# Banded attention: the mask of the maximum's scores moves from a VectorE instruction to TensorE products

## The diff under test

Before the score products, TensorE writes the mask of both heads into the whole bank, by a product of the identity and `mask_q`; the score products then add to it. VectorE takes the maxima of both heads of a bank, negated, in one plain reduction over a view of three dimensions, where it used a custom instruction for each head that adds the mask, reduces, and leaves its result in an accumulator that a second instruction reads.

```diff
@@ def scores(n, k, qt):   # TensorE
                 first = 0 if qt else WIN
+                for pr in range(2):
+                    pe.wait_ge(red_done, n * 2 * STEPS + 2 * qt + pr + 1)
+                    pe.matmul(sc[pr][:, :], env.ident16[:, :], mask_q[:, :], start=True, stop=True)
                 for h in range(2):
                     for pr in range(2):
-                        if h == 0:
-                            pe.wait_ge(red_done, n * 2 * STEPS + 2 * qt + pr + 1)
                         rows = slice(HALF * pr, HALF * pr + MAXROW)
                         mm = pe.matmul(sc[pr][:, h * BAND + first:(h + 1) * BAND], qs[k][rows, h, qt * P:(qt + 1) * P],
-                                       ks[k][rows, h, qt * P - WIN + first:(qt + 1) * P], start=True, stop=True)
+                                       ks[k][rows, h, qt * P - WIN + first:(qt + 1) * P], start=False, stop=True,
+                                       skip_group_check=True)
                         if h == 1:
                             mm.then_inc(sc_done, 1)
@@ def reduce_tile(n, k, qt, beside=None):   # VectorE
                 for pr in range(2):
                     dve.wait_ge(sc_done, n * 2 * STEPS + 2 * qt + pr + 1)
-                    for h in range(2):
-                        j = 2 * pr + h
-                        scores = sc[pr][:, h * BAND + first:(h + 1) * BAND]
-                        ins = dve.tensor_tensor_reduce(scores, scores, mask_q[:, first:BAND], -1.0, -BARRED, ALU.add, ALU.min,
-                                                       accum_out=m1[k][:, j, qt:qt + 1])
-                    ins.then_inc(red_done, 1)
+                    dve.tensor_reduce(m1[k][:, 2 * pr:2 * pr + 2, qt], sc[pr][:, :].rearrange(
+                        "p (h c) -> p h c", h=2)[:, :, first:], AX.X, ALU.max, negate=True).then_inc(red_done, 1)
                     if beside and pr == 0:
                         next(beside, None)
```

## What the kernel has to compute

```python
x = x + _L0_attn_b_ref(_layernorm(x), ...)      # between the two calls of the mixture of experts

q = (x @ Wq + bq).reshape(b, s, H, HD).transpose(0, 2, 1, 3)
k = (x @ Wk + bk).reshape(b, s, H, HD).transpose(0, 2, 1, 3)
v = (x @ Wv + bv).reshape(b, s, H, HD).transpose(0, 2, 1, 3)
scores = jnp.einsum('bhid,bhjd->bhij', q, k) * SCALE
valid = (j <= i) & (j >= i - W + 1)              # W = 32
scores = jnp.where(valid, scores, -jnp.inf)
attn = jax.nn.softmax(scores, axis=-1)
out = jnp.einsum('bhij,bhjd->bhid', attn, v)
```

## Baseline

| what | value |
|---|---|
| median of 3 runs | 1196.72 us (1190.46 to 1198.45) |
| the profiled execution's own time | 1196.98 us |
| its span | 1195.2 us |
| TensorE busy in the span | 1070.7 us (90%) |
| VectorE busy in the span | 957.0 us (80%) |
| ScalarE busy in the span | 689.4 us (58%) |
| first and last `sc` product start | 745.7 and 890.9 us |

### Its profile

The page is one execution under the profiler, slowest core; times in us unless marked ns, Lnnn a source line. Parts: engine busy times, 40 slices in busy tenths (PEclk is TensorE's granted clock), DMA queues, the critical chain, the costliest instruction groups (busy, mean ns, idle before and its releaser), DMA issues. The chain is left out here.

```text
span 1195.2 us, 18649 instructions
## 1 busy us (share of the span) xinstructions
PE 1070.7 (90%) x6278; PEld 427.4 (36%) x6278; DVE 957.0 (80%) x2204; ACT 689.4 (58%) x1051; POOL 421.5 (35%) x352
## 2 busy tenths in 40 slices
PE   5596999999999998999999998677888999999998
PEld 4121222222222334544444443233434544444443
DVE  8599999999998766789887876775775779877775
ACT  2101777787786784566666665254445566666665
POOL 4002253252000012556555555000011565556554
PEclk8555999999998998999999999597987999999999
DMA  8321022022010105657676794013204667677672
GB/s 312 75 53 28 1 77 76 3 75 77 25 29 1 41 2 146 165 151 188 177 184 161 186 208 103 28 42 96 83 15 97 157 161 180 169 194 209 186 181 67
DMA packets 72183, 131.62 MB, mean 110 GB/s; under 512 B 12680, under 2 KB 47624, under 8 KB 72088
## 3 DMA queue, kind: packets, MB, share of 16 engines
q1 hardware_dynamic: 69600, 122.50, 40.1%
q10 hardware_dynamic: 2488, 7.93, 1.9%
HBM read 115.08 MB, written 14.91 MB: 109 GB/s over the span
## 5 line engine op out<-in xcount | busy, mean ns | idle before, releaser
L374 DVE TENSOR_REDUCE Aatt_mx<-Aatt_sc 128x1 f32<-128x512 f32 x512 | 317.8, 684 | 29.1 <-PE Aatt_sc L222 28.7
L325 ACT ACTIVATE Aatt_prob<-Aatt_st 128x1024 f32<-128x1024 f32 x256 | 247.7, 1022 | 81.7 <-PE Aatt_st L231 81.1
L222 PE MATMUL Aatt_sc<-ks,qs 48*128 48x512 bf16 x512 | 173.4, 434 | 41.9 <-DVE Aatt_mx L374 19.8
L1856 POOL TENSOR_TENSOR M1ex_low<-M1ex_hid,M1ex_high 128x512 f16<-128x512 f32 x132 | 152.9, 1158 | 136.0 <-ACT M1ex_high L1755 71.6
L1856 POOL TENSOR_TENSOR M2ex_low<-M2ex_hid,M2ex_high 128x512 f16<-128x512 f32 x132 | 152.9, 1158 | 131.4 <-PE M2ex_acc L1711 73.4
L1749 ACT ACTIVATE M2ex_sil<-M2ex_ring,unscale 128x512 f32<-128x512 f32 x132 | 90.7, 687 | 93.4 <-PE M2ex_ring L1694 93.2
L242 PE MATMUL Aatt_pv<-Aatt_prob,vg 128*32 128x512 f32 x1024 | 143.2, 633 | 0.6 <-ACT Aatt_prob L325 0.6
L1749 ACT ACTIVATE M1ex_sil<-M1ex_ring,unscale 128x512 f32<-128x512 f32 x132 | 90.7, 687 | 90.0 <-PE M1ex_ring L1694 89.5
L1793 DVE SCALAR_TENSOR_TENSOR M2ex_ring<-M2ex_ring,unscale,M2ex_sil 128x512 f32<-128x512 f32 x132 | 99.9, 757 | 41.4 <-ACT M2ex_sil L1749 38.0
L1793 DVE SCALAR_TENSOR_TENSOR M1ex_ring<-M1ex_ring,unscale,M1ex_sil 128x512 f32<-128x512 f32 x132 | 99.9, 757 | 36.8 <-ACT M1ex_sil L1749 33.5
L222 PEld LDWEIGHTS Aatt_sc<-ks,qs 48*128 48x128 bf16 x512 | 37.4, 95 | 241.3 <-DVE Aatt_mx L374 215.6
(11 more groups left out here) (420 smaller groups left out, 1830.3 us busy)
## 6 DMA issues: line engine op xcount, KB each, us to landing
M1ex_cb<-comb SPq DMA_DIRECT2D x130, 256.0 KB, 4.3
M2ex_cb<-comb SPq DMA_DIRECT2D x130, 256.0 KB, 4.2
M_wt<-wsplit SPq DMA_DIRECT2D x132, 192.0 KB, 4.1
wsplit<-split_cut SPq DMA_DIRECT2D x9, 704.0 KB, 4.5
qs<-stack SPq DMA_DIRECT2D x32, 96.0 KB
ks<-stack SPq DMA_DIRECT2D x30, 96.0 KB
split_raw<-in_wg_dram ACTq DMA_DIRECT2D x3, 704.0 KB, 8.2
split_raw<-in_wu_dram ACTq DMA_DIRECT2D x3, 704.0 KB, 12.4
```

The lines of the kernel that those rows point to most:

```text
L222: pe.matmul(sc_bank(k, i)[:, :], qs[k][rows, jp, qt * P:(qt + 1) * P], ks[k][rows, jp, h * CH:(h + 1) * CH], start=True, stop=True).then_i ...
L325: act.activation(prob[e % 4][:, :, :].rearrange("p a c -> p (a c)"), st[pr][:, :, :].rearrange("p a c -> p (a c)"), ACT.Exp, scale=SCALE). ...
L374: dve.tensor_reduce(mx[k][:, m, part // 2:part // 2 + 1], sc_bank(k, i)[:, :], AX.X, ALU.max).then_inc(red_done, 1)
L1856: pool.tensor_tensor(low[q % 3][:, :], hid[q % 3][:, :], high[q % 3][:, :], ALU.subtract).then_inc(low_ready, 1)
```

## A guess before measuring

The prediction took the stage to be bound by neither engine alone, their waits being mostly the bank hand-over between VectorE and TensorE. It summed +28 - 16 - 5 to about +6 us, forecasting 1202 us, range 1186 to 1215.

## Timing with the edit

The edit cost 0.78% of the run time.

| | before | after |
|---|---|---|
| median, 16 runs each | 1195.19 us | 1203.70 us |
| ratio, 95% interval | | 1.0078 (1.0058 to 1.0098) |
| profiled execution's own time | 1196.98 us | 1210.64 us |
| its span | 1195.2 us | 1208.8 us |
| first score product of the banded attention to first product of the last experts | 745.7 to 913.8: 168.1 us | 748.9 to 927.6: 178.7 us |

The account below looks back on a forecast made before the run.

Parts of the forecast that it names:

- a draw between a lighter VectorE and a heavier TensorE: Banded attention: +28 - 16 - 5, about +6 us, forecast 1202 us; chance of within 1% 0.50.
- both terms of the prediction's sum: Banded attention: +28 us of mask products on TensorE, against -16 and -5 us of TensorE's waits given back.
- VectorE loses 20 to 25 us; a plain reduction needs 0.39 to 0.43 us.: Banded attention, 128 banks: one plain reduction over 320 elements replaces custom instructions of 0.586 us a bank; accumulator reads go too.
- TensorE gains 22 to 34 us, 28 in the sum.: Banded attention: 128 mask products of 320 columns, at 0.17 us each pipelined or 0.27 us, on an in-order engine.
- The shorter reductions give back 16 us, and other waits 5.: Banded attention: at most about TensorE's 16.3 us wait for a free bank, and some 5 us of its other waits.
- The second bank's mask stands directly between VectorE's release and its next reduction.: Bank hand-over: this mask and one more score product come ahead of the first finished bank; no separate size given.
- The fast way, 1177 us, is that the hand-over follows VectorE throughout.: Banded attention: VectorE's 20 us come off, about 1177 us; faster by over 1% was given 0.20.
- The slow way, 1218 us, is masks at the slow price with little given back.: Masks at 0.27 us, half the waits go: +34 - 8 - 5, about 1218 us; slower by over 1% 0.30.

## Review

### Why the prediction was right, and where its sum was not

The prediction said 1202 us, within 1%, as a draw between a lighter VectorE and a heavier TensorE; it came out at 1203.7 us, 0.8% slower. The main cause of the outcome is a sum of two parts that are each larger than it. Alone, the plain reduction of both heads, with no mask in the maximum's scores, made the kernel 13.5 us faster (1182.0 us). The 128 mask products took that back and 8.5 us more: 21.7 us. (In the other order: the mask products with VectorE's old instruction cost 15.0 us, and the plain reduction then gave back 6.9.) That the number came so near is in part luck, as both terms of the prediction's sum were too large.

Three runs split the 21.7 us. With eight columns in place of each mask, made over the same 48 rows as the score products, the kernel took 1183.4 us: the place in the order and its waits cost 1.4 us. With eight columns over all 128 rows it took 1197.3 us: the row form costs 13.9 us. With the 320 columns of the mask it took 1203.7 us: the columns cost 6.4 us, and 6.8 us where 128 more such products were put beside the masks of the transposed scores. (The intervals of these ratios are 0.2 to 0.4% to either side, so each part holds to some 4 us, and the 1.4 us may be nothing.) Each part includes what TensorE's clock did in that kernel, which the end of this section takes up.

Point by point:

- *VectorE loses 20 to 25 us; a plain reduction needs 0.39 to 0.43 us.* Nearly: it lost 19.6 us of busy time in the stage; the 112 reductions over 320 elements took 51.0 us, 0.46 each.
- *TensorE gains 22 to 34 us, 28 in the sum.* Right as work, too large as a price. Between kernels that differ in the masks alone its busy time in the stage grew by 24.0 us (plain reduction, 124.6 to 148.6) and by 26.5 us (old instruction, 128.2 to 154.7); from the kernel before to the whole change it grew by 20.3. In time the masks cost 21.7 and 15.0 us. The mask products' own row says 37.3 us of busy time, while the 224 score products behind them fell from 29.4 to 20.0: a row of busy time is not what its instructions add.
- *The shorter reductions give back 16 us, and other waits 5.* This step failed: they gave back 13.5 us without the masks and 6.9 us behind them. TensorE's wait for a free bank fell only from 16.3 to 8.8 us, and its whole idle time in the stage by 9.7. In the opening (the first twelve blocks of scores, done ahead of the first step) TensorE still waits 0.59 us in each block for the pair of reductions, and in the steps its weight loads wait for ScalarE (9.1 us) and for loads of the keys (8.2 us). The two errors nearly cancelled: +28 - 21 was forecast (that is +7; the prediction wrote 6), and +21.7 - 13.5 came, or +15.0 - 6.9.
- *The second bank's mask stands directly between VectorE's release and its next reduction.* Right in the opening and wrong as the price of the whole. In the opening VectorE's wait for a block rose from 0.41 to 0.92 us and a block from 1.65 to 1.81; leaving out the masks of these twelve blocks alone gave 6.4 us back (1197.3 us). But the same order with eight columns over 48 rows cost 1.4 us in all. What the prediction did not see is that it matters over which rows the added product goes, among products over 48 and 51 rows: the score products start 0.14 us behind the transposed ones with nothing between, and each change of form adds about 0.1 us to that stretch, before any column. The Trainium skill, "TensorEngine Tiling (Array Packing)", section "Key Properties", says that changing the tiling mode drains TensorE. The trace agrees in so far as the same eight columns take 0.63 us over 128 rows against 0.41 over 48. The trace does not tell a drain from a late weight load: the load for the 128 rows starts 0.24 us behind the first transposed product, that for the 48 rows 0.08 us.
- *The fast way, 1177 us, is that the hand-over follows VectorE throughout.* Without any mask the kernel stopped at 1182.0 us, so even that bound was not there. *The slow way, 1218 us, is masks at the slow price with little given back.* With the masks and VectorE's old instructions the kernel took 1210.6 us.

Two attempts to take the price off told of its two sides. Finishing one bank before the next shortened a block of the opening to 1.52 us but doubled the changes of form and stopped the pairing of the two row halves: 1230.2 us. Putting all masks of a step in a row took the changes of form between transposed scores and scores away, but TensorE then waited for VectorE's release ahead of the transposed products: 1203.8 us, nothing gained.

How the 13.9 us of the row form come about is shown only in part: they go with TensorE's clock. At full clock a step, from its first transposed product to the next step's, took 1.47 us with eight columns in either form and 1.65 us with the masks. At 1.2 GHz it took 2.01 us with eight columns over 48 rows (815.28 to 817.29), 2.25 over 128 rows (813.06 to 815.31) and 2.75 with the masks (779.01 to 781.76). So the two changes of form cost a step nothing at full clock and 0.24 us at 1.2 GHz. In the one profiled execution of each, the kernel with eight columns over 128 rows was at 1.2 GHz for about 92 us of the stage, that with 48 rows for 45 us. 47 us more at that level are some 21 steps, each 0.78 us longer than at full clock: 16 us, an estimate that would cover the whole price.

The runs without a profile give nearly the same. Over the 47 runs of the kernel before that have a clock on record, the time rises by about 0.25 us for each us more at 1.2 GHz. The two kernels with eight columns differ by 54 us at that level (220 and 166 us on average), which makes some 13 us, again an estimate. By the same rate the 6.4 us are too few for the columns: the whole change had 185 us at 1.2 GHz, 35 less than eight columns over 128 rows, and at an equal clock its columns would cost some 15 us. Why the row form brought more time at 1.2 GHz with eight columns and not with 320 is open. That the clock is the cause of the time, and not its companion, was not tried by itself.

### What to carry to other kernels

Before a small operation is moved onto TensorE, price the two halves of the move apart: here the lighter VectorE was worth 13.5 us alone and only 6.9 us behind the added products, where TensorE had waited 16.3 us for it. Then look at the rows of the products that the added one will stand between: a product over 128 rows among products over 48 and 51 cost 13.9 us more than one over 48 rows, with eight columns in both. Read the granted clock beside such a price, as most of this one went with more time at 1.2 GHz and not with longer steps at full clock. Put such products beside others of the same form, if nothing that they wait for comes later than there: beside the other masks 128 more of them cost 6.8 us and not 21.7 (some 6 us of the gap being the opening, which had none of them there), but nothing was gained where the banks' release had to be waited for earlier.

### What was not expected of the hardware

- 128 products of 8 columns over 128 rows, between products over 48 and 51 rows, cost 15.3 us, with 220 us of the execution at 1.2 GHz; of the same width over 48 rows, 1.4 us, with 166.
- A busy TensorE is not one at full clock: with the banks finished one by one it was busy 194.5 of 205.7 us by the record and had a mean granted clock of 0.70, about 123 us at 1.2 GHz; from 805 to 865 us it was busy 60.00 of 60.00 us at half clock.
- Weight loads can stand behind a product over 128 rows with no wait that the profile shows: in the whole change those of the score products stood 17.3 us behind the masks, and 4.6 us with the masks beside those of the transposed scores. It is not the change of form alone: behind eight columns over the same 128 rows they were idle 1.2 us in all.
